# Last stage of a decoder layer on one core: the probabilities are transposed in an earlier step, and the order of work within a step is changed

### What does this kernel compute?

```python
x = x + attn(layernorm(x))                       # projections, gated convolution, MLP
x = x + softmax(q(layernorm(x)) @ k.T + mask) @ v @ Wo + bo      # per head, 64 keys
h = layernorm(x); probs = softmax(h @ Wg); best = argmax(probs)  # 8 experts
keep = (count of earlier rows with the same best) < 512
x = x + (gate * keep) * (h @ We + be)
```

### What does the change do?

The transposes of the probabilities and their halves move to a position of their own, `PT_AT = 5`, one step ahead of the value product, and stand behind the scores on TensorE. The two counting products move between the first chunk of the scores and the others. VectorE takes the output of n-8 first, and its layer norm statistics last, behind the router and the softmax weights. The bias row times the gate (`gbe`) moves from GpSimd to ScalarE, where it stands first; GpSimd's running count moves up. The reload of a residual buffer is issued one step later. The loop is written out without closures. The diff, cut to its core:

```diff
+        BIAS_AT, S_AT, PT_AT, PV_AT, WE_AT, Y_AT = 3, 4, 5, 6, 7, 8
         ROWS7_AT = 8
         ROWS7 = 2 * TILES - 1
-        STEPS_TAIL = Y_AT
+        STEPS = NSUB + Y_AT
...
                     at_least(pe, sc_done, s)
-                    product3(pe, S_B[:, :], pairs(rows, batch_of(m_w, sb_), KD)).then_inc(s_done, 1)
+                    product3(pe, S_B[:, :], pairs(rows, m_w[:, s // BSUBS], range(0, 1)), stop=False)
+                if real(y):
+                    if y == 0:
+                        pe.wait_ge(c_ones, 1)
+                    pe.wait_ge(oh_done, y + 1)
+                    pe.wait_ge(den_done, y + 1)
+                    pe.wait_ge(seen_done, y + 1)
+                    pe.matmul(LOC_B, tri[:, :], oh[:, y % 2, :], start=True, stop=False)
+                    pe.matmul(LOC_B, ones_b[:, :], seen[:, :], start=False, stop=True)\
+                      .then_inc(loc_done, 1)
+                if real(s):
+                    product3(pe, S_B[:, :], pairs(rows, m_w[:, s // BSUBS], range(1, KD)), start=False)\
+                        .then_inc(s_done, 1)
+                if real(v):
+                    if v == 0:
+                        pe.wait_ge(p_evac, ALL_JOBS)
+                    pe.wait_ge(pr_done, v + 1)
+                    at_least(pe, pt_lo, v)
+                    transpose4(PT_B, ex[:, v % 4, :, :].rearrange("p h n -> p (h n)"), pt_tr)
                 if real(w):
                     pe.wait_ge(xn3_done, w + 1)
                     at_least(pe, t3_lo, w)
-                    transpose4(T3_B, xn3[:, (k - WE_AT) % 2, :], t3_tr)
-                if real(y):
-                    pe.wait_ge(oh_done, y + 1)
-                    pe.wait_ge(den_done, y + 1)
-                    pe.wait_ge(seen_done, y + 1)
-                    pe.matmul(LOC_B, tri[:, :], oh[:, (k - Y_AT) % 2, :], start=True, stop=False)
-                    pe.matmul(LOC_B, ones_b[:, :], seen[:, :], start=False, stop=True)\
-                      .then_inc(loc_done, 1)
+                    transpose4(T3_B, xn3[:, w % 2, :], t3_tr)
                 if real(p):
-                    pb_ = b if k >= PV_AT else b - 1
                     pe.wait_ge(pt_lo, p + 1)
                     at_least(pe, x2_done, p)
-                    product3(pe, PV_B[:, :], pairs(prT[:, (k - PV_AT) % 2], batch_of(vw_w, pb_), PAIRS))\
+                    product3(pe, PV_B[:, :], pairs(prT[:, p % 2], vw_w[:, p // BSUBS], range(PAIRS)))\
                         .then_inc(pv_done, 1)
                 if real(w):
-                    x3 = x3T[:, (k - WE_AT) % 2]
+                    x3 = x3T[:, w % 2]
                     if w == 0:
                         pe.wait_ge(c_lo, 2)
                     pe.wait_ge(t3_lo, w + 1)
                     at_least(pe, eqp_done, w)
                     at_least(pe, den_done, w)
                     at_least(pe, kept_done, w)
-                    product3(pe, R_B, pairs(x3, wg_w, KD)).then_inc(r_done, 1)
+                    product3(pe, R_B, pairs(x3, wg_w, range(KD))).then_inc(r_done, 1)
                     at_least(pe, y_done, w)
-                    product3(pe, WE_BANK[(k - WE_AT) % 2][:, :], pairs(x3, we_w, KD)).then_inc(we_done, 1)
-
-            steps(pe, step, lambda pe: pe.wait_ge(c_ones, 1))
+                    product3(pe, WE_BANK[w % 2][:, :], pairs(x3, we_w, range(KD))).then_inc(we_done, 1)
...
+                    act.wait_ge(gk_done, y + 1)
+                    at_least(act, yb_done, y)
+                    act.activation(gbe[:, :], be_row[:, :], ACT.Copy, scale=gf[:, :]).then_inc(gbe_done, 1)
+                if real(v):
+                    act.wait_ge(pt_tr, v + 1)
+                    at_least(act, pv_done, v - 1)
+                    act.activation(prT[:, v % 2, 0], PT_B[:, :].rearrange("p (k n) -> p k n", k=KD), ACT.Copy,
+                                   scale=PROB_SCALE).then_inc(pt_hi, 1)
                 if real(w):
-                    hi_part(w, t3_tr, x3T[:, (k - WE_AT) % 2, 0], T3_B, t3_hi)
+                    act.wait_ge(t3_tr, w + 1)
+                    act.activation(x3T[:, w % 2, 0], T3_B[:, :].rearrange("p (k n) -> p k n", k=KD), ACT.Copy)\
+                       .then_inc(t3_hi, 1)
...
                         .then_inc(bias_done, 1)
+                if real(y):
+                    pool.wait_ge(loc_done, y + 1)
+                    pool.wait_ge(seen_done, y + 1)
+                    pool.tensor_tensor(seen[:, :], seen[:, :], oh[:, y % 2, :], ALU.add).then_inc(seen_done, 1)
...
                     pool.tensor_tensor(r, r, bo_row[:, :], ALU.add).then_inc(bo_done, 1)
                 if real(y):
-                    pool.wait_ge(gk_done, y + 1)
-                    pool.wait_ge(seen_done, y + 1)
-                    pool.tensor_tensor(gbe[:, :], be_row[:, :], gf[:, :].to_broadcast([P, D]), ALU.mult)\
-                        .then_inc(gbe_done, 1)
                     pool.wait_ge(gbe_done, y + 1)
                     pool.wait_ge(y_done, y + 2)
-                    r = xr[:, k, :]
+                    r = xr[:, y % RING, :]
                     pool.tensor_tensor(r, r, gbe[:, :], ALU.add).then_inc(yb_done, 1)
-                    pool.wait_ge(loc_done, y + 1)
-                    pool.tensor_tensor(seen[:, :], seen[:, :], oh[:, (k - Y_AT) % 2, :], ALU.add).then_inc(seen_done, 1)
...
                 if real(p):
-                    factors(p, k % 2, va3, nm3, rs3, nb3, va3_done, nm3_done, rs3_done, xn3_done, nb3_done)
+                    q = p % 2
+                    pool.wait_ge(va3_done, p + 1)
+                    pool.wait_ge(nm3_done, p + 1)
+                    at_least(pool, xn3_done, p - 1)
+                    pool.tensor_tensor(rs3[:, q:q + 1], va3[:, q:q + 1], mhalf[:, 0:1], ALU.pow).then_inc(rs3_done, 1)
+                    pool.wait_ge(rs3_done, p + 1)
+                    pool.tensor_tensor(nb3[:, q:q + 1], nm3[:, q:q + 1], rs3[:, q:q + 1], ALU.mult)\
+                        .then_inc(nb3_done, 1)
                 if real(s):
-                    q = (k - S_AT) % 4
                     pool.wait_ge(rw_done, s + 1)
-                    pool.tensor_tensor(ex[:, q, :, :], ex[:, q, :, :],
-                                       rw[:, (k - S_AT) % 2, :].unsqueeze(2).to_broadcast([P, HEADS, KEYS]),
+                    pool.tensor_tensor(ex[:, s % 4, :, :], ex[:, s % 4, :, :],
+                                       rw[:, s % 2, :].unsqueeze(2).to_broadcast([P, HEADS, KEYS]),
                                        ALU.mult).then_inc(pr_done, 1)
...
                 if real(y):
                     dve.wait_ge(den_done, y + 1)
                     dve.reciprocal(rden[:, :], den[:, :]).then_inc(rden_done, 1)
                     dve.wait_ge(loc_done, y + 1)
 
-                    dve.scalar_tensor_tensor(kv[:, :], LOC_B, float(CAP), oh[:, (k - Y_AT) % 2, :],
+                    dve.scalar_tensor_tensor(kv[:, :], LOC_B, float(CAP), oh[:, y % 2, :],
                                              ALU.is_le, ALU.mult, accum_out=kept[:, :]).then_inc(kept_done, 1)
                     dve.wait_ge(kept_done, y + 1)
                     dve.wait_ge(rden_done, y + 1)
-                    dve.wait_ge(seen_done, y + 1)
+                    at_least(dve, gbe_done, y)
                     dve.tensor_scalar(gf[:, :], kept[:, :], rden[:, :], None, ALU.mult)
                     dve.tensor_scalar(gk[:, :], kept[:, :], rden[:, :], S_SCALE, ALU.mult, ALU.mult)\
                        .then_inc(gk_done, 1)
-                if real(w):
-                    lo_part(w, t3_hi, x3T[:, (k - WE_AT) % 2], T3_B, t3_lo)
-                if real(y):
                     dve.wait_ge(we_done, y + 1)
                     dve.wait_ge(gk_done, y + 1)
-                    r = xr[:, k, :]
-                    dve.scalar_tensor_tensor(r, WE_BANK[(k - Y_AT) % 2][:, :], gk[:, :], r, ALU.mult, ALU.add).then_inc(y_done, 1)
+                    r = xr[:, y % RING, :]
+                    dve.scalar_tensor_tensor(r, WE_BANK[y % 2][:, :], gk[:, :], r, ALU.mult, ALU.add).then_inc(y_done, 1)
+                if real(s):
+                    dve.wait_ge(s_done, s + 1)
+                    dve.wait_ge(bias_done, s + 1)
+                    at_least(dve, ex_done, s - 1)
+                    dve.scalar_tensor_tensor(sc[:, s % 2, :, :].rearrange("p h n -> p (h n)"), S_B[:, :], -S_SCALE,
+                                             bias[:, s % 2, :, :].rearrange("p h n -> p (h n)"),
+                                             ALU.mult, ALU.subtract).then_inc(sc_done, 1)
+                    dve.wait_ge(sc_done, s + 1)
+                    dve.tensor_reduce(mx[:, s % 2, :], sc[:, s % 2, :, :], AX.X, ALU.min).then_inc(mx_done, 1)
+                if real(v):
+                    dve.wait_ge(pt_hi, v + 1)
+                    dve.scalar_tensor_tensor(prT[:, v % 2, 1], PT_B[:, :].rearrange("p (k n) -> p k n", k=KD), PROB_SCALE,
```

(130 more changed lines are left out.)

### What did one profiled run look like?

How to read it: one execution, slowest core, us unless ns; L and a number is a source line. 1 busy time by engine, 2 the same in 40 slices (tenths; PEclk the granted TensorE clock), 3 DMA queues, 4 the chain that set the end, 5 groups by cost and what they waited for, 6 DMA issues and landing times. The chain is left out here.

```text
span 1305.8 us, 20277 instructions
## 1 busy us (share of the span) xinstructions
PE 1266.0 (97%) x6972; PEld 652.8 (50%) x6972; DVE 791.6 (61%) x1889; ACT 573.2 (44%) x1408; POOL 540.3 (41%) x515
## 2 busy tenths in 40 slices
PE   5999999999999999999999999999998899999996
PEld 1455455445545544554554455455453455555553
DVE  5866357536635742663574365466657677777776
ACT  5643244315324431532443253255256555655553
POOL 1423324504422440342244044234203577877774
PEclk8999999999999999999999999999999899999999
DMA  9700112113021211301121130125012223422111
GB/s 335 240 11 2 33 49 82 33 41 90 3 31 49 82 33 42 90 1 32 49 82 33 41 90 16 29 60 155 1 65 74 89 90 95 113 79 80 57 42 41
DMA packets 95365, 86.69 MB, mean 66 GB/s; under 512 B 73248, under 2 KB 74016, under 8 KB 91296
## 3 DMA queue, kind: packets, MB, share of 16 engines
q1 hardware_dynamic: 94400, 85.31, 22.4%
q10 hardware_dynamic: 864, 0.08, 0.0%
HBM read 44.48 MB, written 24.12 MB: 53 GB/s over the span
## 5 line engine op out<-in xcount | busy, mean ns | idle before, releaser
L70 PE MATMUL bank<-xT,in_w 128*128 128x512 f16 x512 | 194.9, 381 | 3.7 <-DVE work L933 2.4
L71 PE MATMUL bank<-xT,in_w 128*128 128x512 f16 x512 | 194.8, 380 | 0.0
L72 PE MATMUL bank<-xT,in_w 128*128 128x512 f16 x512 | 194.6, 380 | 0.0
L203 POOL TENSOR_TENSOR xn<-xn 128x512 f16<-128x512 f32 x64 | 73.9, 1160 | 163.8 <-ACT xn L199 163.8
L1109 POOL TENSOR_TENSOR hsum<-hsum,hh 128x512 f32<-128x512 f32 x48 | 61.1, 1273 | 164.5 <-DVE hh L968 164.5
L837 ACT ACTIVATE work<-bank 128x512 f16<-128x512 f32 x64 | 37.3, 582 | 160.6 <-PE bank L72 160.6
L859 ACT ACTIVATE hT<-hh 128x512 f16<-128x512 f32 x64 | 40.3, 630 | 142.6 <-DVE hh L968 142.6
L972 DVE SCALAR_TENSOR_TENSOR hT<-hh,hT 128x512 f16<-128x512 f32 x64 | 73.8, 1153 | 44.6 <-ACT hT L859 44.6
L70 PE MATMUL bank<-hT,conv_fc_w 128*128 128x512 f16 x256 | 97.0, 379 | 0.0
L71 PE MATMUL bank<-hT,conv_fc_w 128*128 128x512 f16 x256 | 97.0, 379 | 0.0
L72 PE MATMUL bank<-hT,conv_fc_w 128*128 128x512 f16 x256 | 97.0, 379 | 0.0
(11 more groups left out here) (261 smaller groups left out, 3191.0 us busy)
## 6 DMA issues: line engine op xcount, KB each, us to landing
xs<-in_x_dram SPq DMA_DIRECT2D x8, 1024.0 KB, 5.7
x_scratch<-xs SPq DMA_DIRECT2D x8, 1024.0 KB, 3.9
out_dram<-xs SPq DMA_DIRECT2D x32, 256.0 KB, 2.0
x2t_scratch<-mT SPq DMA_DIRECT2D x7, 1024.0 KB, 3.9
xs<-x_scratch SPq DMA_DIRECT2D x24, 256.0 KB, 3.1
xT<-x2t_scratch SPq DMA_DIRECT2D x4, 1024.0 KB, 6.9
x2T_odd<-x2t_scratch SPq DMA_DIRECT2D x3, 1024.0 KB, 6.5
stage<-in_fc_wT_dram SPq DMA_DIRECT2D x2, 1024.0 KB, 9.8
```

Source lines behind the costliest of these rows:

```text
L70: pe.matmul(out, l_hi, r_hi, start=start and n == 0, stop=False)
L71: pe.matmul(out, l_hi, r_lo, start=False, stop=False)
L72: mm = pe.matmul(out, l_lo, r_hi, start=False, stop=stop and n == last)
L203: pool.tensor_tensor(xhl[:, s % 2, 1, :], xf[:, s % 2, :], xhl[:, s % 2, 0, :], ALU.subtract)\
```

### What were the times without the change?

| what | value |
|---|---|
| time, median of 3 | 1307.11 us (1305.55 to 1307.64) |
| profiled execution | 1307.78 us, span 1305.8 us |
| TensorE (PE) busy | 1266.0 us, 97% |
| VectorE (DVE), ScalarE (ACT), GpSimd (POOL) busy | 791.6, 573.2, 540.3 us |
| a step: first score product, next transposes | 1153.00, 1155.59 us |
| a step: first expert product, and the next step's | 1149.98, 1158.97 us |
| TensorE's idle stretches in the first drain step | 0.41 and 0.52 us |

### Faster or slower?

Change in run time: +0.58%.

The changed kernel takes 1315.55 us (median of 7 runs, 1309.86 to 1317.13) against 1307.12 us (7 runs, 1304.62 to 1307.75) before: ratio 1.0058, 95% interval 1.0046 to 1.0070. The two medians alone are 8.4 us apart, a ratio of 1.0064; the ratio 1.0058 stands for about 7.6 us, as the changed kernel's runs are spread widely. The profiled execution of the changed kernel is one of the long ones, 1317.13 us with a span of 1315.2 us.

A forecast was written before the change was run, and what follows sets the result against it. TensorE, without idle time in steady steps, was taken as the bound, so only the edges could move. Start -1, middle +1, drain +2.3, bias row -0.3 and clock +1 gave +3 us: 1310.0 us, range 1304.5 to 1315.0.

The forecast's parts named there:

- a full steady step can't gain: Steady steps between the edges: TensorE has no idle time and no product is dropped, so none falls under 8.99 us.
- The start: Start of the last stage: a value product fits ahead of the 4.8 us low-half wait; gain put at 1 us.
- The middle: Middle steps: GpSimd's scaled probabilities end some 0.1 us before the next transposes need them; 1 us allowed for small waits.
- The drain: Draining steps without scores: longer waits for probabilities and normalised rows, +2.3 us; the bias row on ScalarE gives back 0.3.
- the price of the lower clock: Drain: TensorE's granted clock falls where it pauses; 1 us allowed for pauses of 2 us.
- The rival: Start: the 4.8 us wait is really filled and the clock stays up, giving 1303 us; faster had 0.22 in all.

### Why the prediction had the direction and missed the size

**Forecast and result.** The forecast was 1310.0 us, about 3 us more than before, with slower as the likeliest outcome (0.48). Measured were 1315.55 us, 8.4 us more and at the upper end of the stated range.

**The cause.** Moving VectorE's layer norm statistics to the end of the step cost the time. With the statistics put back directly behind the residual sum, and every other part of the change kept, the kernel took 1306.73 us against 1306.69 us of the kernel before and 1315.55 us of the changed one. The converse, the kernel before with its statistics alone moved to the end, took 1319.83 us against 1306.65.

**The way it works.** The prediction named it: statistics behind the router and the softmax weights, factors on GpSimd behind them, the scaled probabilities behind those, the normalised rows late as well. In the last score step the softmax weights were done at 1282.28 us and GpSimd scaled the probabilities at 1284.20, 1.92 us later, behind the factors; with the statistics put back it began as soon as the weights were done. Moving that one product ahead of the factors on GpSimd brought the kernel to 1310.76 us, and the drain's wait for probabilities from 2.05 to 0.21 us.

**That a full steady step can't gain** was right: TensorE had no idle time there before, and in a plain middle step it still has none.

**The start** was the step with the wrong sign: forecast 1 us less, measured 3.1 us more up to the second transposes of normalised rows, about 2.6 us on equal work. The 4.8 us wait for the low half of the probabilities was indeed partly filled with a value product, but TensorE's pauses there grew from 7.80 to 9.01 us in all. The first value product now waits for the first two sets of probabilities (2.46 and 1.29 us), so the residual sum behind it began at 1011.55 us instead of 1009.43. The normalised rows, which stand ahead of the split of the expert weights on ScalarE, followed, and VectorE's part of the split began at 1017.36 us instead of 1014.91. So the router's product began at 1023.05 us as against 1023.00. Then the expert product, behind a pause of 3.64 us, ran at the lower clock. This pause is not owed to the statistics: with them put back it was 3.64 us again, but the expert product behind it ran at the higher clock, 0.38 us a product. With the pauses filled by spare products the start took 32.15 us instead of 34.94, and 31.84 before.

**The middle** was forecast at 1 us and measured 1.6. It lies in three steps in which ScalarE also normalises the last tile: transposes begin at 1131.40 and 1141.06 us, 9.66 us a step instead of 8.99. The forecast's small waits were there, 0.31 us each, but not in every step.

**The drain** was forecast to wait 2.3 us more, less 0.3 us for the bias row on ScalarE, which no run tried alone, plus 1 us for the lower clock. The waits were about right: 2.05, 1.53, 1.53 and 1.42 us, 6.5 in all, against 4.07 before, 2.5 more. The drain as a whole grew from 27.39 to 32.31 us; most of the rest is the lower clock: at 1287.06 and 1308.40 us a product takes 0.63 us instead of 0.38. Filling the pauses alone brought the drain to 28.98 us and the kernel to 1310.65 us, 4.9 us below the changed kernel.

**The terms that failed** are so the start, forecast at -1 us and measured at +3.1, and the price of the lower clock, put at 1 us for the drain and at nothing for the start. Filling the pauses gave back 3.3 us in the drain and 2.8 at the start, though the kernel before also loses some clock at the start.

**The rival**, that the 4.8 us wait is filled and the clock stays up, at 1303 us, did not come about: the pause moved to the router's product, 3.64 us long, and the clock fell behind it.

The Trainium skill ("TensorE: Matmul & The Clock Gate", section on HAM oscillation) describes a loss of this kind: in its example the wait for a DMA in every tile of a loop sends the array back to the half-rate clock, and the next tile starts slow. The drain agrees, with a wait for GpSimd in the place of the DMA: behind 2.05 us of idle time a product took 0.63 us instead of 0.38. It is not so behind every wait, as the 3.64 us with the statistics put back show.

### What carries over to other kernels?

When work is moved to the end of an engine's step, follow its result through every in-order queue behind it: here a 1.2 us block of statistics held a product on GpSimd that did not need it, and rows on ScalarE that held others. Judge the move where no full step of TensorE covers lateness: at the start, in the drain, and in steps where an engine has extra work. Allow for a TensorE pause to cost more than its length: here filling the pauses gave back about half of the loss, although the products that filled them took the time of the pauses. A part of a change that costs can hide parts that are harmless: put parts back singly before undoing all.

### What was not expected of the hardware?

The same pause isn't always followed by the lower clock. Ahead of the second score product both kernels idle 2.10 us; before, a product 1.3 us later took 0.60 us, in the changed kernel 0.38. A pause of 3.64 us ahead of the router was followed by expert products of 0.63 us in the changed kernel, and by products of 0.38 us with the statistics put back. Four middle pauses of 1.45 to 1.83 us, with the statistics last in the old order, were followed by full-speed products, a drain pause of 2.05 us in the changed kernel by slow ones. In line with that the changed kernel's time goes with its granted clock: 1315.6 to 1317.1 us in the four runs with a mean of 0.989, 1312.76 us at 0.991, 1310.71 and 1309.86 us at 0.994 and 0.993. So the same kernel's runs lie 7.3 us apart, against 3.1 us before. More pauses don't always mean more spread: with the transposes back in the step of their product TensorE waited longest, and five runs lay 2.7 us apart. What decides the clock in a given run was not tried.
